# Adjacency loads of the odd units issued by GpSimd in a graph-attention layer on eight cores

**Profile.** The page is one execution under the profiler, slowest core; times in us unless marked ns, Lnnn a source line. Parts: engine busy times, 40 slices in busy tenths (PEclk is TensorE's granted clock), DMA queues, the critical chain, the costliest instruction groups (busy, mean ns, idle before and its releaser), DMA issues.

```text
span 202.0 us, 4883 instructions; the slowest of 8 cores (198.1 to 202.0 us)
## 1 busy us (share of the span) xinstructions
PE 171.0 (85%) x1827; PEld 140.1 (69%) x1827; DVE 171.4 (85%) x382; ACT 177.2 (88%) x491; POOL 19.6 (10%) x35
## 2 busy tenths in 40 slices
PE   7977500575999999979999999999998999999970
PEld 5444200454787788868888888888886798888860
DVE  0196999999999999899999999999996967558573
ACT  2199979999999999989999999999999699999311
POOL 8000100960000000000000000000000001013303
PEclk9996965599999999999999999999999999999995
DMA  2999988799952999998499998057990000000000
GB/s 29 310 309 298 367 211 320 279 234 320 266 225 55 334 274 272 276 310 254 146 284 313 294 315 321 3 208 240 261 302 36 3 0 14 4 13 16 13 26 26
DMA packets 8550, 39.29 MB, mean 194 GB/s; under 512 B 976, under 2 KB 3408, under 8 KB 4432
## 3 DMA queue, kind: packets, MB, share of 16 engines
q1 hardware_dynamic: 8528, 39.00, 62.0%
HBM read 38.47 MB, written 0.52 MB: 193 GB/s over the span
## 4 chain that ended last, share of the span: by engine, by line
DVE 39%; PE 23%; DMA 18%; issue 12%; ACT 4%; SPq 1%; DVEq 0%; POOLq 0%; POOL 0%; ACTq 0%
PE acc L485 18%; DMA adj<-adj 12%; DVE V L861 9%; DMA xT_all<-xT 6%; DVE WBD L927 5%; DVE xT_all L879 5%; DVE C L887 3%; DVE C L974 2%; DVE xT_all L887 2%; DVE T L983 2%; DVE C L879 2%; PE stat L432 1%; PE acc L413 1%; ACT xT_all L649 1%; DVE xT_all L974 1%
## 5 line engine op out<-in xcount | busy, mean ns | idle before, releaser
L485 PE MATMUL acc<-WBD,T 128*128 128x256 bf16 x512 | 112.9, 272 | 0.0
L662 ACT ACTIVATE above<-rows,tab 128x256 fp8e4<-128x256 f32 x256 | 102.7, 724 | 0.4 <-PE rows L458 0.4
L485 PE MATMUL acc<-WBD,C 128*128 128x256 bf16 x256 | 56.8, 273 | 0.7 <-issue 0.4
L485 PE MATMUL acc<-WBD,xT_all 128*128 128x256 bf16 x256 | 56.2, 273 | 0.0
L485 PEld LDWEIGHTS acc<-WBD,T 128*128 128x128 fp8e5 x512 | 50.1, 98 | 5.7
L861 DVE TENSOR_SCALAR V<-adj 128x2048 uint8<-128x2048 int32 x32 | 38.7, 1216 | 2.7 <-DMA adj<-adj 2.6
L413 PE MATMUL acc<-W_sb,xT_all 128*128 128x128 f32 x128 | 19.3, 301 | 16.9 <-ACT WBD L678 14.7
L649 ACT ACTIVATE xT_all<-rows,tab 128x256 fp8e4<-128x256 f32 x72 | 33.2, 926 | 0.0
L649 ACT ACTIVATE C<-rows,tab 128x512 fp8e4<-128x512 f32 x44 | 26.1, 768 | 7.3 <-PE rows L391 7.3
L413 PEld LDWEIGHTS acc<-W_sb,xT_all 128*128 128x128 f32 x128 | 16.9, 207 | 20.8 <-issue 20.8
L485 PEld LDWEIGHTS acc<-WBD,C 128*128 128x128 fp8e5 x256 | 25.0, 98 | 5.9 <-issue 2.5
(11 more groups left out here) (97 smaller groups left out, 153.8 us busy)
## 6 DMA issues: line engine op xcount, KB each, us to landing
adj<-adj SPq DMA_DIRECT2D x32, 1024.0 KB, 7.7
xT_all<-xT SPq DMA_DIRECT2D x8, 512.0 KB, 11.0
xN<-x SPq DMA_DIRECT2D x1, 512.0 KB, 10.3
out<-xN SPq DMA_DIRECT2D x8, 64.0 KB, 1.5
accS<-WT SPq DMA_DIRECT2D x1, 64.0 KB, 1.9
W_sb<-W SPq DMA_DIRECT2D x1, 64.0 KB, 6.0
id_sb<-ident SPq DMA_DIRECT2D x1, 64.0 KB, 15.1
a_sb<-a_cols SPq DMA_DIRECT2D x1, 1.0 KB, 2.3
```

The costliest lines, as they stand in the source:

```text
L485: last = nc.tensor.matmul(acc_of(j)[:, side * 2 * F:(side + 1) * 2 * F], masks[:, i, t * P:(t + 1) * P].bitcast(fp8e5), moving[:, c, side, :],
L662: last = nc.scalar.activation(by_chunk(above[:, k % NA], k)[:, i, :].bitcast(fp8), thr[n][:, 0:BLOCKS[n]], ACT.Relu, scale=-BIG, bias=tab[ ...
```

**Old kernel.**

| what | value |
|---|---|
| time, median of 3 runs (lowest to highest) | 202.53 us (201.94 to 203.18) |
| the profiled execution's own time | 203.82 us |
| its span, slowest core (all cores) | 202.0 us (198.1 to 202.0) |
| busy: TensorE / VectorE / ScalarE / GpSimd | 171.0 / 171.4 / 177.2 / 19.6 us |
| adjacency loads | 32 of 1,024 KB, median 7.7 us from issue to landing |
| SyncE's wait for `valid_made`, in total | 126.2 us |

**Computes.**

```python
h = x @ W                                     # 8192 x 128
e = leaky_relu((h @ a_src)[:, None] + (h @ a_dst)[None, :], 0.2)
valid = (adj > 0) & (h.sum(axis=1) != 0)[None, :]      # adj: 8192 x 8192 int32
att = where(valid, softmax(where(valid, e, -1e9), axis=1), 0)
L, top = valid.sum(axis=1), att.max(axis=1)
attention = where(att >= 1e-4, att, 0) * L[:, None]
attention = where((top > 1e-4)[:, None], attention, 0)
x = layernorm(x + elu(h + attention @ h))     # without scale and shift
```

**Patch.** From unit 7 on, the loads of odd units are issued by GpSimd, on its own DMA queue, in its instruction stream between the setup and the layer norm's steps. They count on semaphores of their own, so that a buffer's two sources of loads stay apart; `valid_masks` waits on the one that belongs to its unit. SyncE issues all the others in the same order as before. Buffers, releases, sizes and addresses are unchanged.

```diff
+        adj_by_gpsimd = [sem(f"adj_by_gpsimd{k}") for k in range(NADJ)]
...
+        def by_gpsimd(k):
+            return k >= 7 and k % 2 == 1
+
+        def load_signal(k):
+            return (adj_by_gpsimd if by_gpsimd(k) else adj_loaded)[k % NADJ]
+
+        def load_adj(queue, k):
...
+            wait(queue, valid_made, k - NADJ + 1)
...
+                queue.dma_start(adj[:, k % NADJ, at:at + some * b],
+                                adj_blocks[n][first // CH][:, first % CH * b:(first % CH + some) * b]
+                                ).then_inc(load_signal(k), 16)
...
             for k in range(0, 19):
-                load_adj(k)
+                if not by_gpsimd(k):
+                    load_adj(sp, k)
             sp.dma_start(xN[:], x.rearrange("(t p) f -> p t f", p=P)).then_inc(xb_loaded, 16)
             for k in range(19, 32):
-                load_adj(k)
+                if not by_gpsimd(k):
+                    load_adj(sp, k)
...
-                loads = [max(1, CHU[block(i)[0]] // CH) for i in range(k % NADJ, k + 1, NADJ)]
-                dve.wait_ge(adj_loaded[k % NADJ], 16 * sum(loads))
+                loads = [max(1, CHU[block(i)[0]] // CH) for i in range(k % NADJ, k + 1, NADJ)
+                         if by_gpsimd(i) == by_gpsimd(k)]
+                dve.wait_ge(load_signal(k), 16 * sum(loads))
...
                              ).then_inc(own_scales, 1)
+            for k in range(7, UNITS, 2):
+                load_adj(pool, k)
             for j in range(OWN):
```

More of the change, by code:

```diff
@@ L331, in own @@
             return table[:, FIRST[n] // P:FIRST[n] // P + TILES[n]]
+        def by_gpsimd(k):
[3 more added lines that the diff above has]
+        def load_adj(queue, k):
+            n, u = block(k)
+            b = BLOCKS[n]
+            wait(queue, valid_made, k - NADJ + 1)
+            c = chunks_of(k)
+            for first in range(c[0], c[-1] + 1, CH):
+                some = min(CH, CHU[n])
+                at = (first - c[0]) * b
+                queue.dma_start(adj[:, k % NADJ, at:at + some * b],
+                                adj_blocks[n][first // CH][:, first % CH * b:(first % CH + some) * b]
+                                ).then_inc(load_signal(k), 16)
         blk = ctx.enter_context(nc.Block())
@@ L338, in _ @@
             sp.dma_start(a_sb[:, 0:2], a_cols).then_inc(a_loaded, 16)
[L340 to L351, removed]
             def load_x(q):
```

**Forecast.** The prediction took nearly full engines and waits ending in the loads of units 15 and 31 to bound the kernel. It summed 202.5 + 2.5 (unit 31) + 1.0 (unit 15) = 206.0 us, range 202.4 to 211.0 us.

**After the run.** Run time went up by 3.6%.

| what | before | with the change |
|---|---|---|
| time, median of 4 runs | 202.53 us (201.94 to 203.18) | 209.87 us (209.32 to 210.41) |
| ratio, 95% interval | | 1.0363 (1.0312 to 1.0414): slower |
| span of the profiled execution, slowest core | 202.0 us | 207.5 us |
| spans of all cores | 198.1 to 202.0 us | 200.6 to 207.5 us |
| TensorE / VectorE / ScalarE busy | 171.0 / 171.4 / 177.2 us | 174.2 / 171.8 / 177.6 us |

What follows compares the result with a forecast made beforehand.

Steps and rivals of the forecast that it cites:

- What bounds the kernel: waits that end with a load, in two stretches, at units 15 and 31: At 77 to 90 and 145 to 158 us, TensorE idles 1.03 and 1.32 us, ending in waits for adjacency loads.
- unit 21 gives nothing: The load at 103.44 us also moves to GpSimd's queue, but had no idle time, so it adds nothing.
- TensorE, VectorE and ScalarE are all nearly full from 60 to 196 us: From about 60 to 196 us, all three engines were said to have almost no idle time.
- GpSimd's issue is slower and unsteady: Expected from GpSimd's small operations, 0.59 to 6.00 us beside a busy VectorE; SyncE's issue takes 0.33 to 0.38 us.
- 2.5 us of added latency for a load: For a load moved to GpSimd, an estimate between 0.6 us and 6 us of GpSimd's small operations.
- Two queues can delay the earlier of two loads in flight: Sharing the DMA engines between two queues can delay the earlier load; no separate size was given.
- On unit 31 all of 2.5 us reaches the end, on unit 15 about 1 us survives: Behind unit 31's mask TensorE runs closed to 195.7 us, keeping 2.5 us; queued work leaves 1.0 us at unit 15.
- the sum of 3.5 us: The added time forecast for the whole kernel: 2.5 us from unit 31 plus 1.0 us from unit 15.
- queued work behind it: At unit 15 the engines have work queued behind the load, so only about 1 us of its delay survives.
- The way to the other side: Odd loads land in 5.7 us; unit 31 gives back 1.74 us, making 200.8 us; no chance of its own.

**Why the prediction was right about the direction and wrong about the size.**

**The main cause.** The change took 209.87 us where the kernel before took 202.53 us, because two urgent loads began to share the DMA engines with the loads behind them. Adjacency load k (the load of unit k, from which VectorE makes mask k) had little slack at units 15 and 29: before the change it landed at most 1.0 and 1.7 us ahead of its mask on any core. Each of the two is followed about 1.1 us later by the release of a load that nobody needs for several microseconds (16 and 30). On one queue the urgent load goes first. With the odd loads on GpSimd's queue and the even ones on SyncE's, both are served at once, and the urgent one lands with the other: load 15 took 9.9 us from release to landing where it took 7.3 us (medians of the cores), load 29 9.8 us where it took 8.2 us. Giving GpSimd these two loads and no other made the kernel slower by 3.74%, as much as the whole change (3.63%), as far as the runs can tell. Holding the two followers back until the urgent loads had landed left 0.77%, and giving the two urgent loads back to SyncE left 0.63%.

In the profiles the span of the median core rose from 200.0 to 205.2 us. Of these 5.2 us, 2.9 lie between masks 14 and 15, 1.2 between masks 28 and 29, and 1.1 between masks 15 and 28, where TensorE's clock fell on seven of the eight cores (more on this below).

By this, the trace and the runs agree with what the Trainium skill says of the rings: in "DMA: Bandwidth & Descriptors", section "SWDGE vs HWDGE vs iDMA", each DMA engine has internal queues, GpSimd's loads and SyncE's feed different ones, and the engine goes round them in turn. With loads 15 and 29 alone on GpSimd's queue, 1.05 MB of it and 1.26 MB of SyncE's moved in the same 10 us.

Point by point:

- *What bounds the kernel: waits that end with a load, in two stretches, at units 15 and 31.* Right on the stretches and on unit 15. Unit 31 was the tight load of the profiled core before (1.74 us of wait), but with the change it was not the one that counted. Load 29, a tight load too (its mask started 0.2 us behind the landing on the slowest core before), moved mask 29, and load 31, released by mask 28 and with no load behind it, landed in 6.1 us on the slowest core, 2.6 us ahead of its mask. Only two of the eight cores had waited for load 31 before (1.74 and 0.32 us). Where 31 stayed with GpSimd and 15 and 29 went back to SyncE, no core waited for it. That unit 21 gives nothing was right: with the change no core waited for it.
- *TensorE, VectorE and ScalarE are all nearly full from 60 to 196 us.* Right up to 167 us only: from 167 to 196 us VectorE was busy for 18.91 of 29 us and ScalarE for 22.29. The sum does not hang on it, since TensorE was busy for 28.67 us there.
- *GpSimd's issue is slower and unsteady.* Right, and seen: 0.53 us against 0.33 us, and 0.96 to 2.7 us beside certain operations of VectorE. But the prediction put nearly all of its added latency there. An issue 1.1 us later in the old queue cost 0.51%, and eleven loads of GpSimd without the tight pair 0.63%.
- *2.5 us of added latency for a load.* Load 15 landed 2.6 us later after its release, load 29 1.7 us, load 31 0.15 us earlier (medians of the cores). That 2.5 us fits load 15 is luck: it was taken from the length of GpSimd's small operations, but with the followers held back load 15, still issued by GpSimd, landed 6.8 us after its release, and so the 2.6 us came from the two queues at once.
- *Two queues can delay the earlier of two loads in flight.* This was the main mechanism. It stood in one sentence and had no term of its own. On core 1 it was worth 2.9 us of transfer on load 15 (3.4 us became 6.3), where the first packet's lateness was 1.0 us (1.7 us after the release of before, 2.7 us now).
- *On unit 31 all of 2.5 us reaches the end, on unit 15 about 1 us survives.* This is the step that failed, and with it the sum of 3.5 us. Unit 31 gave nothing. Unit 15, from mask 14 to mask 15, gave 2.9 us as a median of the cores (3.9 became 6.8 us) and 3.9 us on core 1, and no part of it was made up later: from mask 15 to 28 the cores took 0 to 2.4 us longer, not less. The prediction had read "queued work behind it" into engines that were full: before the change VectorE was busy for 12.86 of the 13 us from 90 to 103 us, and ScalarE for all of them, so nothing there could make the delay up. Unit 29, which had no term, gave 1.2 us (1.7 became 2.9).
- *206.0 us, a range of 202.4 to 211.0 us.* The time was 209.87 us: inside the range, but 7.3 us above before where 3.5 us were forecast (some 6 us, if the 203.9 us that the kernel before took beside the later runs are taken).
- *The way to the other side: an odd load lands in 5.7 us on its own queue.* Load 31 came near (6.1 us on the slowest core), and nobody waited for it, but loads 15 and 29 cost more than that gave back.

**What gave the 0 to 2.4 us after mask 15.** TensorE idled 4.0 us for the row sums of unit 15 on core 1, where it had idled 0.5 us before (the waits, from the list of who waited for whom, first before and then with the change), and then its granted clock fell; the windows of core 1 show it:

```profile
PE stat L432 <- DVE C L887: 0.5, 1, 0.5
```

```profile
PE stat L441 <- DVE C L897: 4.0, 1, 4.0
```

```profile
89.00:92.00 3.00, 1.01 (x17) 0.50 (x18) 3.00 (x5) 0.00 (x0) 0.00 (x0) 0.62 0.95 210
92.00:96.00 4.00, 4.00 (x24) 2.94 (x21) 2.82 (x13) 3.92 (x12) 0.00 (x0) 0.50 0.89 320
96.00:99.00 3.00, 3.00 (x26) 2.62 (x25) 2.93 (x7) 1.67 (x5) 0.00 (x0) 0.90 0.21 62
```

0.50 is the lower level, 1.2 GHz of 2.4. With the change, and with loads 15 and 29 alone on GpSimd, 14 of 16 cores had such a fall. From mask 15 to 28, the ten on which it lasted 3.4 us took 60.4 to 60.6 us and the four on which it lasted 6.8 us took 61.2 to 61.9 us; the two cores without it took 59.5 and 59.8 us, and before the change seven of the eight took 59.4 to 59.7 us (the eighth, which waited 0.6 us for load 21, 60.2 us). None of the 14 waited for a load between masks 15 and 28. So about 1 us goes with the short fall and about 2 us with the long one. This is a comparison between cores and not an experiment, and time can be lost there in another way: with all loads from 7 on by GpSimd, three cores without a fall took 60.9 to 61.7 us, and they had waited for loads 21, 22 or 28. With 28 further matmuls on zeros in TensorE's wait for unit 15 the clock stayed up on seven cores, but the kernel was not measurably faster than the change (1.0348 against 1.0363); its own matmuls, up to 3 us, cost time too. The clock's part stays open within that, and it is not the main one.

**What is left open.** The 0.5 to 0.8% that stay with the followers held back, with the two urgent loads given back, and with the two loads released a mask later in the old kernel were not taken apart. The change was not run again beside these kernels. Neither load 15 nor load 29 was moved alone; that load 15 gave the larger part is read from the masks.

**What to carry to other kernels.**

A queue is also a priority. Before a stream of loads is split over two queues, look for the load that its user has no slack for and for what will be released while it moves: in this kernel two loads of 32 decided most of 3.6%, while the median landing time of the slowest core improved. If a second queue is needed, keep an urgent load and its follower on the same one, or hold the follower back; and expect a price for plain loads by GpSimd beside a busy VectorE: with every load from 7 on there the kernel took 1.55% longer.

**What the runs showed of the hardware.**

- **GpSimd's issue waits for some operations of VectorE, and not for others.** Over five kernels 444 of 600 of its issues of 1 MB took 0.53 to 0.56 us. They took 0.96 us (a few up to 1.2) where a mask (`TENSOR_SCALAR`, 128x2048 int32 to uint8) was running, and mostly 1.56 us or 2.69 us where one or two masks started during the issue. Each of these ended about 0.12 us behind the last mask. Four short `TENSOR_SCALAR` operations in a row (128x256 f32 to uint8, L889) held it up too, to 1.2 to 1.8 us. `TENSOR_TENSOR` and `SCALAR_TENSOR_TENSOR` on uint32 (L984, L897) didn't hold it up. The Trainium skill, "SBUF — State Buffer", section "A bandwidth-pool intuition that's wrong (but worth ruling out)", tells of the same: a VectorE operation that holds the port pair shared with GpSimd keeps GpSimd from writing descriptors until about 115 ns behind its end. The trace agrees, with 0.11 us behind the two masks at 142.24 us. SyncE's issues took 0.33 us beside the same masks.
- **A load by GpSimd starts little later when nothing is in its way.** Load 19 had its first packet 1.2 us after the issue on core 0 (1.5 us after its release), and 1.0 us after either on SyncE's queue on core 1 before; from issue to landing it took 5.1 and 4.9 us.
- **The loss differs by core.** In one execution the cores took 200.6 to 207.5 us with the change, and 198.1 to 202.0 us before. With the change every core waited for load 15, from 1.6 to 4.3 us where it had been 0 to 1.2 us, and seven had the fall of the clock on top; the metric takes the slowest.
